# One spare bin of 32 slots per group and pair of tiles, 16 slots for each tile, with one indirect gather per pair

### What does this kernel compute?

```python
# two message layers
m = jnp.concatenate([h[row], h[col]], axis=-1)
m = jax.nn.relu(m @ msg_W1[l].T + msg_b1[l])
m = m @ msg_W2[l].T + msg_b2[l]
agg = jax.ops.segment_sum(m, col, num_segments=h.shape[0])
upd = jnp.concatenate([h, agg], axis=-1) @ upd_W[l].T + upd_b[l]
h = _layer_norm(h + upd, ln_g[l], ln_b[l])
...
# three linear layers
agg = jax.ops.segment_sum(h[src], dst, num_segments=n) * inv_deg
h = agg @ Wl[i].T + bl[i] + h @ Wr[i].T
```

### Which lines change?

The two tiles of a pair share one spare cell of 32 slots per group. An added row `band`, 0 for the first tile's columns and 16 for the second's, is added to the ranks of the overflowing edges by one more matmul, so that the second tile's slots begin at the 17th. The index lists of the two tiles are added into one list per pair, and spare slots of the first tile beyond the 16th no longer count as placed. Each pair has one gather. In the message layers GpSimd waits for it and then raises a semaphore by 2, one for each tile. In the linear layers both far matmuls read one buffer, and the gather of the next pair waits for the second of them.

```diff
+BAND = GW // 2
...
-        ovidx = sb("ovidx", [128, NT], I32)
+        ovidx = sb("ovidx", [128, PAIRED], I32)
-        ovrow = sb("ovrow", [128, 2, D])
+        ovrow = sb("ovrow", [128, D])
...
                 pe.matmul(at, below_bf[:], otot.rearrange("p (g o) -> p g o", o=1).to_broadcast([128, 2 * RG, RK]), start=True, stop=False)
+                pe.matmul(psOver, ones_bf[0:1, :], band[0:1, :], start=False, stop=False)
...
             step.did(dve.tensor_scalar(filled, to_slots[:, :, 0:NT].rearrange("p g t k -> p g (t k)"), 0.0, None, ALU.is_gt))
+            step.did(dve.tensor_scalar(in_band[:], row1[:], float(SPARE_J * GW + BAND), None, ALU.is_le))
...
-            step.did(dve.tensor_scalar(ovint[spare], ovf[spare], -1.0, 0.0, ALU.add, ALU.max))
+            step.did(dve.tensor_scalar(ovf[spare], ovf[spare], -1.0, 0.0, ALU.add, ALU.max))
+            first_of = filled.rearrange("p g (q w k) -> p g q w k", w=2, k=KS)[spare, :, :, 0, SPARE]
+            step.did(dve.tensor_scalar(first_of, first_of, in_band[spare], None, ALU.mult))
             step.did(dve.tensor_reduce(placed[:, 1:2], selfs[:, 1:NT + 1], AX, ALU.add))
+            step.last()
+            both = ovf.rearrange("p g (q w) -> p g q w", w=2)
+            step.did(dve.tensor_tensor(ovint[spare], both[spare, :, :, 0], both[spare, :, :, 1], ALU.add))
             step.last()
...
-            with pool.Fori(0, NT) as i:
-                hold(pool, "pool", f_gat, i * VISIT[1] + visit_done(-1, kk, VISIT[1] - 1, 2))
+            with pool.Fori(0, PAIRED) as i:
+                hold(pool, "pool", f_gat, i * (2 * VISIT[1]) + visit_done(-1, kk, VISIT[1] - 1, 2))
                 far_rows(i)
+                pool.wait_ge(f_over, i * 16 + (l * PAIRED + 1) * 16)
+                pool.sem_inc(f_far, 2)
...
                     if ks[at] == SPARE:
-                        pe.wait_ge(f_over, i * 16 + (l * NT + tile + 1) * 16)
+                        pe.wait_ge(f_far, i + (l * NT + tile + 1))
...
-            def far_rows(i, u):
-
-                hold(pool, "pool", l_ovd[u], i + (l * PAIRED + 1))
-                pool.tensor_copy(ovcur[:, u:u + 1], ovidx[:, bass.ds(i * 2 + u, 1)]).then_inc(l_ovi, 1)
-                hold(pool, "pool", l_ovi, i * 2 + (l * NT + u + 1))
-                pool.indirect_dma_start(ovrow[:, u, :], None, rows_dram, bass.IndirectOffsetOnAxis(ap=ovcur[:, u:u + 1], axis=0)
-                                        ).then_inc(l_ovr[u], 16)
+            def far_rows(i):
+
+                hold(pool, "pool", l_ovd[1], i + (l * PAIRED + 1))
+                pool.tensor_copy(ovcur[:, 0:1], ovidx[:, bass.ds(i, 1)]).then_inc(l_ovi, 1)
+                hold(pool, "pool", l_ovi, i + (l * PAIRED + 1))
+                pool.indirect_dma_start(ovrow[:], None, rows_dram, bass.IndirectOffsetOnAxis(ap=ovcur[:, 0:1], axis=0)
+                                        ).then_inc(l_ovr, 16)
...
             with pool.Fori(0, PAIRED) as i:
-                if l:
-                    for u in range(2):
-                        far_rows(i, u)
-                else:
-                    far_rows(i, 0)
+                far_rows(i)
+                if l == 0:
 
                     hold(pool, "pool", l_from, group_done(i, l, -1, 2))
                     own_slots(bass.ds(i * 2 + 1, 1), 1)
-                    far_rows(i, 1)
...
-                pe.wait_ge(l_ovr[u], i * 16 + 16 * (l * PAIRED + 1))
+                pe.wait_ge(l_ovr, i * 16 + 16 * (l * PAIRED + 1))
                 pe.wait_ge(l_ovo[u], i + (l * PAIRED + 1))
-                pe.matmul(psA[u][0:P, 0:D], ovone[:, u, 0:P], ovrow[:, u, :], start=False, stop=False, skip_group_check=True).then_inc(l_ovd[u], 1)
+                pe.matmul(psA[u][0:P, 0:D], ovone[:, u, 0:P], ovrow[:], start=False, stop=False, skip_group_check=True).then_inc(l_ovd[u], 1)
```

More of the change, by code:

```diff
@@ L220, in build @@
         row1 = sb("row1", [128, 1])
+        band = sb("band", [128, BOTH], BF16)
+        in_band = sb("in_band", [128, 1])
         tilec = sb("tilec", [128, 2, NT + 2])
@@ L338, in build @@
         from_slots = carve([128, RG, NT, KS], BF16)
-        ovint = carve([128, RG, NT], I32)
+        ovint = carve([128, RG, PAIRED], I32)
         carve = carver(Hf, NT * D)
@@ L504, in build @@
         f_over = sem("cells_overflow_rows_gathered")
+        f_far = sem("cells_overflow_rows_ready_for_tiles")
         h_rows = sem("linear_rows_stored")
@@ L507, in build @@
         l_ovi = sem("linear_overflow_index_copied")
-        l_ovr = [sem(f"linear_overflow_rows_gathered{u}") for u in range(2)]
+        l_ovr = sem("linear_overflow_rows_gathered")
         l_ovo = [sem(f"linear_overflow_onehots_ready{u}") for u in range(2)]
@@ L1273, in far_rows @@
                 pool.tensor_copy(ovcur[:, 0:1], ovidx[:, bass.ds(t, 1)]).then_inc(f_ovi, 1)
-                hold(pool, "pool", f_ovi, t + (l * NT + 1))
+                hold(pool, "pool", f_ovi, t + (l * PAIRED + 1))
                 pool.indirect_dma_start(ovrows.rearrange("p c d -> p (c d)"), None, table_dram[0],
@@ L2244, in _ @@
             pool.memset(Sb, 0.0)
+            pool.memset(band[:, 0:COLS], 0.0)
+            pool.memset(band[:, COLS:BOTH], float(BAND))
             pool.memset(abias[:], 0.0).then_inc(s_pset, 1)
```

### What did one profiled run look like?

The page is one execution under the profiler, slowest core; times in us unless marked ns, Lnnn a source line. Parts: engine busy times, 40 slices in busy tenths (PEclk is TensorE's granted clock), DMA queues, the critical chain, the costliest instruction groups (busy, mean ns, idle before and its releaser), DMA issues.

```text
span 3483.5 us, 221017 instructions
## 1 busy us (share of the span) xinstructions
PE 2975.2 (85%) x88750; PEld 2732.7 (78%) x88750; DVE 2568.7 (74%) x5708; ACT 2074.1 (60%) x3898; POOL 814.7 (23%) x1162
## 2 busy tenths in 40 slices
PE   3665666599989998799989997789888799999998
PEld 2544454499988887699988886688888799999998
DVE  6899998577766666677766665699999865556554
ACT  1333333577766666777766665667777555555555
POOL 1212114300022225400022225234333411111111
PEclk7777777899999999899999999799999899999999
DMA  3000001566656662466656664155555478877888
GB/s 69 8 6 6 6 6 42 139 183 183 184 158 165 167 169 77 136 183 186 185 154 164 170 165 99 31 169 171 170 170 170 141 222 275 274 237 231 272 263 247
DMA packets 449075, 527.00 MB, mean 151 GB/s; under 512 B 155684, under 2 KB 323014, under 8 KB 448995
## 3 DMA queue, kind: packets, MB, share of 16 engines
q1 hardware_dynamic: 415959, 499.03, 48.4%
q0 software_dynamic: 8000, 16.40, 4.6%
q10 hardware_dynamic: 25035, 10.60, 1.2%
HBM read 417.18 MB, written 108.65 MB: 151 GB/s over the span
## 4 chain that ended last, share of the span: by engine, by line
PE 66%; DVE 14%; issue 8%; DMA 3%; SPq 3%; POOL 2%; ACT 2%; DVEq 1%; POOLq 0%; ACTq 0%
PE psum L1313 18%; PE psum L1542 16%; PE psum L1331 9%; PE psum L1317 9%; PE psum L1529 4%; DVE arena L1581 4%; PE psum L1509 3%; PE psum L687 1%; PE psum L1517 1%; DVE Hf L924 1%; POOL arena L2017 1%; DVE AGGf L969 1%; PE psum L2073 1%; DVE Hf L1063 1%; POOL tabf L2000 1%
## 5 line engine op out<-in xcount | busy, mean ns | idle before, releaser
L1313 PE MATMUL psum<-tabf,arena 125*32 125x128 f16 x40256 | 1111.8, 220 | 59.4 <-issue 17.4
L1317 PE MATMUL psum<-arena 96*32 96x128 f16 x20928 | 1063.0, 221 | 41.8 <-issue 41.8
L1313 PEld LDWEIGHTS psum<-tabf,arena 125*32 125x32 f16 x40256 | 947.0, 97 | 151.7 <-issue 98.5
L1364 ACT ACTIVATE arena<-psum 128x512 f32<-128x512 f32 x1300 | 776.8, 598 | 421.1 <-PE psum L1317 355.7
L1317 PEld LDWEIGHTS psum<-arena 96*32 96x32 f16 x20928 | 700.1, 95 | 41.3 <-issue 31.7
L1542 PE MATMUL psum<-tabr,cellr 125*125 125x256 f32 x5000 | 622.8, 285 | 13.5 <-ACT cellr L1460 13.5
L1542 PEld LDWEIGHTS psum<-tabr,cellr 125*125 125x125 f32 x5000 | 605.4, 188 | 14.9 <-issue 14.9
L1331 PE MATMUL psum<-arena 128*32 128x129 f32 x10400 | 563.1, 277 | 0.5 <-issue 0.3
L1460 ACT CAST cellr<-arena 125x630 fp32r<-125x630 f16 x500 | 360.1, 721 | 273.3 <-PE psum L1542 200.3
L1571 ACT CAST arena<-psum 125x500 f16<-125x500 f32 x625 | 359.3, 578 | 152.4 <-PE psum L1509 109.9
L1460 DVE CAST cellr<-arena 125x630 fp32r<-125x630 f16 x500 | 244.0, 488 | 247.2 <-PE psum L1542 234.2
(11 more groups left out here) (306 smaller groups left out, 4567.5 us busy)
## 6 DMA issues: line engine op xcount, KB each, us to landing
arena<-cells_kept SPq DMA_DIRECT2D x500, 315.0 KB
cells_kept<-arena SPq DMA_DIRECT2D x625, 126.0 KB
arena<-slots_turned_from SPq DMA_DIRECT2D x152, 384.0 KB
tabf<-slots_turned_from SPq DMA_DIRECT2D x150, 384.0 KB
arena<-slots_turned_from SPq DMA_DIRECT2D x50, 512.0 KB
tabf<-slots_turned_from SPq DMA_DIRECT2D x50, 512.0 KB
arena<-slots_turned_to SPq DMA_DIRECT2D x152, 96.0 KB
tabf<-slots_turned_to SPq DMA_DIRECT2D x150, 96.0 KB
```

Of the source, the lines that this page charges most:

```text
L1313: pe.matmul(psCell[b][q:q + GW, g * D:(g + 1) * D], fr, rows, start=g == 0 and p == 0, stop=False, tile_position=(0, q), skip_group_check= ...
L1317: m = pe.matmul(psCell[b][q:q + GW, g * D:(g + 1) * D], toB[part][:, here + q:here + q + GW], cur[:, part, g, :], start=g == 0 and 4 * k + ...
L1364: act.activation(msgs[:, SLOT[pos], :, 0:D], psCell[SLOT[pos]].rearrange("p (c d) -> p c d", d=D), ACT.Relu).then_inc(f_msg, 1)
```

### How long did it take before?

| what | value |
|---|---|
| median of 3 runs | 3485.99 us (3478.19 to 3486.13) |
| profiled execution: its own time, its span | 3485.43 us, 3483.5 us |
| TensorE matmul busy | 2975.2 us, 85% |
| VectorE busy | 2568.7 us, 74% |
| ScalarE busy | 2074.1 us, 60% |
| GpSimd busy | 814.7 us, 23% |
| DMA queue of the indirect gathers (q0) | 8000 packets, 16.40 MB, 4.6% of 16 engines |
| DMA queue of the direct transfers (q1) | 415959 packets, 499.03 MB, 48.4% |
| chain that ended last | PE 66%, DVE 14%, issue 8%, DMA 3%, SPq 3%, POOL 2%, ACT 2% |

### What was expected?

The prediction took TensorE to bound the message layers and the two layers that read kept cells. It summed 3486 - 3 (gather waits) + 2 (sort) + 5 (late gathers) = 3490 us, range 3474 to 3516.

### Faster or slower?

New time over old: 0.985, so faster.

The changed kernel takes 3432.22 us, the median of 4 runs (3428.36 to 3438.12), against 3486.06 us before (4 runs, 3478.19 to 3493.4): a ratio of 0.985, with an interval of 0.983 to 0.9869. That is 54 us less, and outside the range on record (3474 to 3516 us, with 3490 us as the likeliest).

The account below looks back on a forecast made before the run.

Parts of the forecast that it names:

- The step that failed: Message and linear layers: GpSimd and DMA work removed pays only where TensorE waits for gathered rows, at most 3.5 us back.
- TensorE is the bound in the second and third linear layer: Layers reading kept cells: TensorE busy 344.12 of 350 us, so nearly all of the 75 gathers removed from linear layers lies off the path.
- The shared buffer leaves the gather 6.14 us: Last two layers: gather needs 5.8 us of 6.14; some of 50 pairs late, mean 0.1 us, 5 us more.
- The feared slower kernel of 3516 us: Last two layers: gather lands at about 5 us, each of 50 pairs waits 0.6 us, 30 us more; chance of slower 0.32.
- The sort pays 0 to 3 us: Sort: one more small matmul for each of 25 pairs and two vector operations at its end, 0 to 3 us more.

### Why was the prediction wrong?

**The main cause.** Issuing an indirect gather on GpSimd stops TensorE in the message layers for about 1 us, though TensorE waits for nothing of it. The change halves the gathers there, 100 to 50. They lie in the second pass of each message layer, and these two passes went from 389.5 us each to 362.2 and 366.1 us, 50.7 us in sum, where the whole span fell by 50.5 us. With a second gather put back into the changed kernel at its old place, its rows read by nothing, the time was 3486.37 us and the first of these passes 388.3 us. With a longer piece of vector work on GpSimd in its place it was 3430.31 us and 362.2 us, and with a plain transfer of as many bytes 3436.71 us and 362.7 us.

**The step that failed.** The prediction held that GpSimd's and the DMA engines' work lies off the path, so that taking it away pays only where TensorE waits for the gathered rows: at most 3.5 us. It took these waits, 3.2 and 0.3 us, as all that a gather can cost. They are what the landing costs; the issue costs TensorE about 1.0 us more, under no wait's name. With the second gather moved to the middle of a tile, three visits (groups of matmuls) later, and awaited by nobody, the kernel took 3478.5 us: the stop came along. Where this gather was cut to 32 rows it took 3487.42 us: the stop did not shrink. The row on which the step rested, TensorE busy for 344.12 of 350 us, is one of the second linear layer. In the message layers' second pass TensorE was busy for 360.00 of 389.5 us, and there the 29.5 us of idle time were not asked about.

**What the trace of before had shown of it.** Two waits of TensorE in the message layers, each of which the profile puts down to "issue" (no releaser seen): line, us in total, times, longest. First before, then the same two lines after:

```profile
PE psum L1317 <- issue: 41.8, 80, 4.3
...
PE psum L1313 <- issue: 17.4, 29, 4.0
```

```profile
PE psum L1326 <- issue: 27.5, 48, 4.0
...
PE psum L1330 <- issue: 9.5, 10, 4.1
```

The prediction does not mention them. L1317 of before is L1330 after, and went from 41.8 us in 80 pieces to 9.5 us in 10; L1313 is L1326, and went the other way, from 17.4 to 27.5 us. So the named idle time fell by 22.2 us of 50.7 only. The rest lies in busy time: for the same matmuls PE is busy for 360.00 and 362.38 us of the two passes before and for 344.77 and 349.45 us after. Busy time does not say how densely it is filled: in the 1 us ahead of a gather 78 matmuls make 1.00 us of it, and in the 1 us after the stop 42 make 0.94 us.

**TensorE is the bound in the second and third linear layer, and work taken off GpSimd there gives nothing.** This step held. With 50 gathers fewer these two layers take 702.0 us after 704.5 us. Windows around a gather in the second linear layer after the change (its gather runs from 2903.60 to 2904.57) show TensorE untouched by it. The columns are the stretch and its length, the busy time of PE, PEld, DVE, ACT and POOL with the number of instructions, the granted clock, the DMA share and GB/s:

```profile
2902.60:2903.60 1.00, 1.00 (x11) 1.00 (x10) 0.59 (x2) 0.31 (x1) 0.19 (x2) 1.00 0.81 260
2903.60:2904.60 1.00, 1.00 (x10) 1.00 (x10) 0.60 (x3) 0.72 (x1) 0.96 (x1) 1.00 0.93 285
2904.60:2905.60 1.00, 1.00 (x11) 1.00 (x10) 0.79 (x3) 0.72 (x1) 0.00 (x0) 1.00 0.93 217
```

The first linear layer, 25 gathers fewer, takes 517.0 us after 514.0 us.

**The shared buffer leaves the gather 6.14 us, of which it needs 5.8; some will be late, 5 us.** The times of this step were right and the loss did not come. In the changed kernel a far matmul, which adds the gathered rows to a tile, stands at 2902.00, the gather at 2903.60 and the next far matmul at 2908.20. The gather lands 4.1 us after its issue (median; 3.6 to 5.8), so at 2907.7 by the median, half a microsecond early. TensorE's waits for these rows:

```profile
PE psum L1526 <- DMA ovrow<-rows_of_h,ovcur: 4.0, 2, 2.4
```

That is 4.0 us in all, in 2 waits, against 3.2 us before: the term was 0.8 us and not 5. The feared slower kernel of 3516 us did not come either. Its wait of 0.6 us a pair was also set too high by its own rows: with a landing at 5 us they give 1.61 + 5 - 6.14 = 0.47 us, 24 us for 50 pairs and not 30.

**The sort pays 0 to 3 us.** This held: the first pass begins at 651.2 instead of 649.5 us, 1.7 us later.

**The record, the landing and the stop.** The profile's record of a gather on GpSimd is 1.2 us long, its rows land 4.2 us after the issue, and neither says that TensorE is held. The Trainium skill, "Perfetto Trace Analysis", section "DMA Instruction — SWDGE (GPSIMD)", says that such a record ends when the last descriptor is written and not when the data has moved. The traces agree: GpSimd is done 1.2 us after the start, the rows land 4.2 us after it. The Trainium skill's page "DMA: Bandwidth & Descriptors", section "Anatomy of one DMA — SWDGE (gpsimd) path", gives a fit of 2.0 us and the bytes at 436 GB/s for a DMA from GpSimd. By it 128 rows of 512 bytes take 2.15 us, an estimate. The plain transfer of that size landed in 2.3 us here, the gather in 4.2 us, so of the two only the plain one is near the fit.

**What stays open.** Why the stop is there in the message layers and not in the second and third linear layer. They differ in the number of matmuls, some 76 in a microsecond against 10 or 11, and also in the shape of the matmuls (32 columns of weights against 125) and the table that is gathered from. In the first linear layer the trace can't tell. There, after the change, a gather runs from 2418.48 to 2419.44, and TensorE has 0.99 us of idle time before 2419.75:

```profile
PE psum L1518 <- issue: 23.3, 24, 1.0
```

But VectorE ends at 2419.69 an operation of the kind whose result TensorE's matmuls there read, and TensorE's waits at this line are 60.4 us in all before the change and 61.9 us after. Nor is it shown which part of the issue stops TensorE. It is in the indirect form only, and it is not proportional to the rows. It is not the gather's traffic, since the mid-tile gather's queue moved no packet between 1107.03 and 1108.50, when TensorE was held. It is not the loading of code either: from 960 to 1340 us the two instruction queues moved 4 packets in all before the change, beside 50 gathers, and 7 after.

### What carries over to other kernels?

An engine's waits tell what it pays for a transfer's landing and not what another engine's issuing does to it. Where TensorE pauses inside a dense run of small matmuls, "<-issue", look at what GpSimd begins at that moment, and compare the time of like iterations with and without it: here a tile took 7.6 us with a gather and 6.6 us without. Merge indirect gathers that run beside such a run, even where nothing waits for them; fewer rows in each gained nothing here. Where TensorE takes few, long matmuls, as in the later linear layers here, the same merge gave nothing.

### What did the runs show of the hardware that was not expected?

- An indirect gather issued by GpSimd cost a dense stream of small matmuls about 1 us. In the first message layer it was 1.04 us where it met the start of the loop, 0.96 us in the middle of it, and 1.03 us with 32 rows in place of 128. In the second layer the one in the middle cost 0.78 us.
- A plain DMA from GpSimd with the same bytes and packets, 0.69 us in issue, cost 0.5 us in a pass of 25 of them (362.7 us against 362.2 us). Three vector additions in its place cost nothing that can be seen.
- The same kind of gather beside 10 or 11 long matmuls a microsecond cost TensorE nothing that can be seen.
- A wait of GpSimd for a transfer that nobody needed, ahead of one that TensorE did need, cost more than all the gathers of these passes: 3621.53 us with it and 3478.5 us without.
